# One projection step for each block of an attention layer instead of two

## What was changed

The three products of all four pairs are now made in step 0, in one accumulation of twelve matmuls, and added to the rows once. Step 4 keeps the key-sum product (L882) alone. The counts waited for are halved to match.

```diff
             at_sum, at_inverse, at_divide, at_high, at_low = 4, 5, 5, 6, 6
-            at_out = (0, 4)
+            at_out = 0
...
-            def halves(pb, part):
-                return 2 * (pb - QUAD - 1) + part + 1
+            def quarters(pb):
+                return pb - QUAD
...
-                    if j > LEAD and (j - LEAD - 1) % TPB in at_out:
+                    if j > LEAD and (j - LEAD - 1) % TPB in (at_out, at_sum):
                         n = j - LEAD - 1
-                        if n // TPB > QUAD:
-                            pe.wait_ge(b_added, halves(n // TPB, at_out.index(n % TPB)))
+                        if n % TPB == at_out and n // TPB > QUAD:
+                            pe.wait_ge(b_added, quarters(n // TPB))
                         if n % TPB == at_sum and n // TPB > 0:
                             pe.wait_ge(b_log, n // TPB)
...
-                def project(pb, part):
+                def project(pb):
                     quad = projection(pb)[0]
                     if pb == QUAD + 1:
                         pe.wait_ge(b_wo_low, 4)
                     pe.wait_ge(b_ctx_low, QUAD * (quad + 1))
-                    if halves(pb, part) > 1:
-                        pe.wait_ge(b_added, halves(pb, part) - 1)
-                    products(bank_out, pb, 2 * part, True, False)
-                    products(bank_out, pb, 2 * part + 1, False, True).then_inc(b_proj, 1)
+                    if quarters(pb) > 1:
+                        pe.wait_ge(b_added, quarters(pb) - 1)
+                    for part in range(QUAD):
+                        mm = products(bank_out, pb, part, part == 0, part == QUAD - 1)
+                    mm.then_inc(b_proj, 1)
...
-                    if kt in at_out and pb > QUAD:
+                    if kt == at_out and pb > QUAD:
                         odd_slot(n)
-                        project(pb, at_out.index(kt))
+                        project(pb)
...
-                        act.wait_ge(b_proj, 2 * QUAD * (pb // QUAD - 1))
+                        act.wait_ge(b_proj, QUAD * (pb // QUAD - 1))
...
-                    if kt in at_out and pb > QUAD:
-                        dve.wait_ge(b_proj, halves(pb, at_out.index(kt)))
+                    if kt == at_out and pb > QUAD:
+                        dve.wait_ge(b_proj, quarters(pb))
                         add_output(bank_out, pb)
```

More of the change, by code:

```diff
@@ L930, in _ @@
                 sum_keys(BLOCKS - 1)
-                pe.wait_ge(b_added, halves(BLOCKS - 1, 1))
+                pe.wait_ge(b_added, quarters(BLOCKS - 1))
                 pe.wait_ge(b_exp2, 2 * UNITS)
@@ L1094, in _ @@
                 for pb in range(BLOCKS, BLOCKS + QUAD + 1):
-                    dve.wait_ge(b_proj, halves(BLOCKS - 1, 1) + pb - BLOCKS + 1)
+                    dve.wait_ge(b_proj, quarters(BLOCKS - 1) + pb - BLOCKS + 1)
                     if pb == BLOCKS + QUAD:
-                        dve.wait_ge(b_added, halves(BLOCKS - 1, 1) + 1)
+                        dve.wait_ge(b_added, quarters(BLOCKS - 1) + 1)
                     add_output(bank_last[pb - BLOCKS], pb)
```

## The program it belongs to

```python
qkv = layernorm(x) @ W_attn                  # q: 16 heads x 16, k: 4 x 16, v: 4 x 64
q, k = rope(q), rope(k)
scores = einsum('bkgqd,bkld->bkgql', qg, k) / 4
probs = softmax(scores, axis=-1)
ctx = einsum('bkgql,bkle->bkgqe', probs, v)  # to rows of 16 * 64
x = x + ctx @ W_out + b_out                  # float32
x = x + ffn(layernorm(x))
```

## Where the time went without the edit

| what | value |
|---|---|
| median of 3 runs | 1219.9 us (1218.48 to 1220.12) |
| the profiled execution | 1219.9 us, its span 1218.1 us |
| TensorE matmul busy | 1170.5 us, 96% of the span, 99% in the middle |
| ScalarE busy | 994.8 us, 82% |
| VectorE busy | 848.7 us, 70% |
| GpSimd busy | 815.1 us, 67% |
| additions to the rows (L1068) | 123 of 411 ns |
| granted TensorE clock | 0.984 of full speed |

### Profiler output for the unedited kernel

One profiled execution on the slowest core, in us unless ns is written; L12 is line 12 of the kernel. 1 busy time (PEld: TensorE's weight loads), 2 busy tenths in 40 slices (PEclk: granted clock), 3 DMA queues, 4 the chain that ended last, 5 costly groups with the idle time before them and its releaser, 6 DMA issues. The chain is left out here.

```text
span 1218.1 us, 19812 instructions
## 1 busy us (share of the span) xinstructions
PE 1170.5 (96%) x5824; PEld 497.3 (41%) x5824; DVE 848.7 (70%) x1347; ACT 994.8 (82%) x2101; POOL 815.1 (67%) x907
## 2 busy tenths in 40 slices
PE   7994989999999999999999999999999999999997
PEld 5862223333333333333333333333333333333664
DVE  6877666777777777777777777777777777773586
ACT  4654888998899899898989899999899998897342
POOL 6770898777777777777777777777777777778220
PEclk9995999999999999999999999999999999999998
DMA  8565211112121111111121212221222222100011
GB/s 263 191 196 157 55 39 50 50 50 50 50 49 50 48 49 49 47 45 41 43 48 47 50 50 51 50 50 50 50 50 51 50 50 50 37 3 2 18 61 61
DMA packets 64763, 74.58 MB, mean 61 GB/s; under 512 B 25761, under 2 KB 39826, under 8 KB 64658
## 3 DMA queue, kind: packets, MB, share of 16 engines
q1 hardware_dynamic: 64098, 72.54, 22.1%
q10 hardware_dynamic: 560, 0.79, 0.2%
HBM read 53.36 MB, written 19.92 MB: 60 GB/s over the span
## 5 line engine op out<-in xcount | busy, mean ns | idle before, releaser
L1046 DVE TENSOR_REDUCE negm<-ps 128x1 f32<-128x1024 f32 x512 | 625.2, 1223 | 285.9 <-PE ps L838 285.9
L767 POOL TENSOR_TENSOR key_sums<-key_sums,probs 128x512 f32<-128x512 f32 x384 | 490.4, 1277 | 218.7 <-ACT probs L1008 208.4
L1008 ACT ACTIVATE probs<-ps 128x512 f32<-128x512 f32 x1024 | 558.1, 603 | 75.9 <-PE ps L853 70.7
L867 PE MATMUL ps<-probs,vg 128*64 128x512 f32 x2048 | 550.3, 616 | 1.0 <-ACT probs L1008 0.8
L958 ACT ACTIVATE ps<-ps,negm 128x1024 f32<-128x1024 f32 x256 | 279.5, 1092 | 13.0 <-DVE negm L1046 13.0
L838 PE MATMUL ps<-k,q 48*128 48x512 f32 x1024 | 258.0, 504 | 19.0 <-ACT ps L958 15.6
L838 PEld LDWEIGHTS ps<-k,q 48*128 48x128 f32 x1024 | 97.0, 187 | 427.4 <-issue 245.7
L853 PE MATMUL ps<-q,k 50*128 50x512 f32 x1024 | 208.8, 403 | 3.2 <-ACT probs L1008 2.4
L867 PEld LDWEIGHTS ps<-probs,vg 128*64 128x64 f32 x2048 | 107.1, 135 | 159.1 <-ACT probs L1008 93.3
L764 POOL TENSOR_TENSOR key_sums<-probs 128x512 f32<-128x512 f32 x64 | 81.4, 1272 | 53.9 <-ACT probs L1008 53.9
L853 PEld LDWEIGHTS ps<-q,k 50*128 50x128 f32 x1024 | 97.3, 186 | 25.7 <-ACT probs L1008 16.7
(11 more groups left out here) (86 smaller groups left out, 889.1 us busy)
## 6 DMA issues: line engine op xcount, KB each, us to landing
q<-qk_parts SPq DMA_DIRECT2D x384, 64.0 KB, 2.8
qk_parts<-parts_t SPq DMA_DIRECT2D x16, 512.0 KB, 4.3
k<-qk_parts SPq DMA_DIRECT2D x64, 128.0 KB
vg<-v_rows SPq DMA_DIRECT2D x32, 256.0 KB, 8.2
v_rows<-v_out SPq DMA_DIRECT2D x8, 512.0 KB, 5.3
k<-qk_parts SPq DMA_DIRECT2D x64, 64.0 KB
q<-shift_rows SPq DMA_DIRECT2D x256, 2.0 KB
out_dram<-v_out SPq DMA_DIRECT2D x16, 256.0 KB, 2.2
```

The source lines that it names most:

```text
L767: nc.gpsimd.tensor_tensor(total, total, new, ALU.add).then_inc(b_sum, 1)
L867: mm = nc.tensor.matmul(ps[h * DV:(h + 1) * DV, bank_ctx, :], vg[pb // 2 % KRING][:, kt, :], probs[:, n % RING, h, :], start=(kt == 0), st ...
L1008: nc.scalar.activation(probs[:, n % RING, h, :], ps[:, bank_scores(n, h), :], ACT.Exp).then_inc(b_exp2, 1)
L1046: nc.vector.tensor_reduce(negm[:, pb % 4, j % TPB:j % TPB + 1], ps[:, bank:bank + 2, :], AX.XY, ALU.max, negate=True).then_inc(b_max, 1)
```

## Forecast, written ahead of the run

The prediction took TensorE to set the pace, with ScalarE's chain limiting what leaving step 4 saves: 0.69 - 0.50 = +0.19 us a block, times 59 blocks, +11 us, so 1231 us, between 1218 and 1239 us.

## On the chip

Run time went up by 1.4%.

The change made the kernel slower: 1236.8 us median of 4 runs (1235.75 to 1239.53) against 1220.0 us (4 runs) before, a ratio of 1.0138 with a 95% interval of 1.0125 to 1.0152. The profiled execution of after took 1237.25 us, its span is 1235.3 us against 1218.1 us.

The account below looks back on a forecast made before the run.

Parts of the forecast that it names:

- TensorE paces the blocks before the change, ScalarE follows closely: Where the change acts, TensorE was taken to set the pace, 99% busy and without gaps, with ScalarE close behind.
- The margin read from the timeline: Scores product at 657.97 against its needed exponential, done about 657.80: ScalarE was read as 0.17 us ahead, signalling included.
- Step 0 grows by 0.69 us: Six more projection products in step 0, one every 0.115 us, were to add 0.69 us.
- Step 4's products take 0.90 us, of which only about 0.50 us comes off the path: Step 4 loses 0.90 us of TensorE work, but ScalarE's chain lets the stretch shrink only about 0.50 us (0.33 to 0.60).
- One entry into the projection costs 0.2 us besides its products: On TensorE, each entry into the projection was to cost about 0.2 us besides its products.
- TensorE gets a new wait of 0.3 to 0.5 us: With step 4's products gone, TensorE was to wait 0.3 to 0.5 us for ScalarE's chain up to the scores product.
- +0.19 us a block, +11 us, 1231 us: Net of 0.69 - 0.50 us a block, times 59 blocks, forecast 1231 us; slower by over 0.2% had chance 0.73.
- VectorE's 59 saved additions are off the path: The 59 additions of 0.41 us saved on VectorE were to leave the kernel's time unchanged.
- The strongest way to the other side: ScalarE's chain has more give through overlap, TensorE keeps 0.21 us a block: 12 us less, 1208 us; faster given 0.17.

## Review

### Why the prediction was right, and where its sizes were off

**The main cause.** The change kept all of TensorE's projection work and took half of it away from the one place in the block where ScalarE needs the time. Six of the twelve products of a block stood in step 4, ahead of the inverse of the key sums; without them ScalarE's chain of inverse, two summed exponentials, a copy and the exponentials of steps 5 to 8 becomes what TensorE waits for, about 0.5 us a block, while the merging itself saves 0.195 us. A block grew from 15.66 to 15.94 us, 59 times, 16.5 of the 16.8 us. The place is the cause and not the merging: with the same twelve products in one piece in step 4 instead of step 0 the kernel took 1222.3 us against 1236.8. And the wait is for ScalarE: with the logarithm of the inverse left out, which takes 0.48 us out of ScalarE's chain in step 5, the kernel after took 1224.2 us, 12.6 less, and its block fell by 0.228 us, while the same edit on the kernel before moved it from 1220.75 to 1215.7 us, 5.1 less, and its block by only 0.026 us. The growth of step 0 isn't what makes TensorE wait: with step 4's products taken out and step 0 left at six, the waits were the same to 0.01 us.

Point by point:

- *TensorE paces the blocks before the change, ScalarE follows closely.* Right. The margin read from the timeline, 0.17 us with signalling included, was already used up: the shorter inverse in the kernel before removed a wait of 0.04 us.
- *Step 0 grows by 0.69 us.* Mis-sized. From the scores product made ahead of step 1 to the one made in step 4 the mean over 18 blocks grew from 7.64 to 8.43 us, by 0.78. The products took 1.615 - 0.904 = 0.71 us of it (0.1185 us each, not 0.115), and 0.07 us is waiting for ScalarE that shows only behind the scores product ahead of step 1, whose pair of matmuls is drawn 0.50 us long instead of 0.40.
- *Step 4's products take 0.90 us, of which only about 0.50 us comes off the path.* Right: the stretch from the scores product made in step 4 to the one made ahead of the next step 1 went from 8.02 to 7.51 us in the mean. With step 4's products removed and nothing added to step 0, a block lost 0.44 us of these 0.90.
- *One entry into the projection costs 0.2 us besides its products.* Right as a term of TensorE's own time: 1.810 us in two entries, 1.615 us in one. In the kernel after the wait outweighs it. The Trainium skill, "TensorEngine Tiling (Array Packing)", section "Key Properties", says that a change of the tiling mode drains TensorE; the trace is in line with it: the projection's products use the whole array, their neighbours parts of it, the first product takes 0.22 us to the next (650.48 - 650.26 in the kernel before) and the others 0.115, and the last to the key sums again 0.22 (651.16 - 650.94). No run changed the tiling to show that this is the reason.
- *TensorE gets a new wait of 0.3 to 0.5 us.* Right in size, 0.47. But I named only one place, the scores product of step 1. The other is the wait for the PSUM bank of the key sums, 0.25 us right after step 4's context product. It was not in the prediction. As it lies within the stretch that ScalarE's chain sets anyway, it didn't change the sum, but it remained when that chain was shortened, and with it the block stayed at 15.71 us.
- *+0.19 us a block, +11 us, 1231 us.* The direction and the mechanism held, the size was small by a third: +0.28 us a block, 16.8 us. The term that was mis-sized is the growth of the step with the twelve products, 0.78 us for 0.69.
- *VectorE's 59 saved additions are off the path.* Right: VectorE was busy 15.7 us less, and the kernel was slower. That the bank is held longer costs nothing that could be seen either: with the same twelve products and one addition in step 4 the kernel took 1222.3 us.
- *The strongest way to the other side, that overlap gives ScalarE more room and TensorE keeps the 0.21 us, 1208 us.* It didn't happen. ScalarE's instructions do overlap, by about 0.11 us (exponentials at 643.26 for 1.09 us, the next instruction at 644.24), and that had been counted. The Trainium skill, "ScalarE: Activation LUTs", section "What ACT_TABLE_LOAD costs", gives about 93 ns for the overlap of activations in a row; the trace agrees.

### What to carry to other kernels

When one engine is 99% busy and another has a chain just as long within one part of the loop, work of the first that can float is also padding for the second. Before floating work is merged into one place, look in the order of time at what each place covers (here step 4 covered ScalarE's chain around the inverse, and step 0, by the trace alone, VectorE's copy of the context) and compare each engine's chain between two points, not its busy share. A saving on the busier engine, here 0.2 us, is lost as soon as what is taken out of a stretch exceeds the other engine's slack there by more than that saving: here 0.9 us went and only 0.5 came off.

### What was not expected of the hardware

- TensorE's busy share hides waits. In the kernel after TensorE shows 15.82 us busy of 16 between 640 and 656 us, though a block has 0.5 us of waiting: a scores pair behind a wait is drawn up to 0.50 us long instead of 0.40, and all of that counts as busy. The distances from start to start showed it, the idle times of the matmuls only 0.18 us of it.
- Each of the two places for floating products covered another engine's wait of about the same size: 0.265 us at the context product of step 0 when all twelve products stand in step 4 (VectorE's copy of the context ends last there, ScalarE's exponentials 0.1 us earlier), 0.25 us at the bank of the key sums when step 4 has none.
- That second wait is a matter of PSUM banks: the scores for the maxima of the next odd unit need the bank that holds the key sums, and ScalarE's inverse still reads it. The Trainium skill, "Perfetto Trace Analysis", section "Optimization Strategy", says that a gap that repeats on the engine which should be saturated can mean too little SBUF or PSUM; the trace agrees, with [0.18 <-ACT rope_c L985] before L839 in each of the 20 blocks between 500 and 814 us.
